# Lambda vectors of a differential attention loaded and reduced in the projection block in place of the attention block

## What was changed

Loads, tiles and semaphores of the lambda computation move from the attention block to the projection block. The loads stand on the same queue, behind x and the projection weights. Multiply and sum stand on VectorE between the second and the third batch of normalisation, the exponential on ScalarE between the second and the third copy of turned rows, subtract and add on VectorE after the last normalisation. `neglam` lives in an outer scope, and GpSimd's wait for it is gone, since the barrier lies between.

```diff
@@ projection block, sync engine
             sp.dma_start(wqkv[:, :], dram["L0_attn_w_qkv"]).then_inc(w_in, 16)
+            for n, name in enumerate(("L0_attn_lambda_q1", "L0_attn_lambda_k1", "L0_attn_lambda_q2",
+                                      "L0_attn_lambda_k2")):
+                sp.dma_start(lamv[:, n, :], dram[name].partition_broadcast(P)).then_inc(lam_in, 16)
             sp.dma_start(ctx_rows[:, :, :], dram["ctx_1024"].rearrange("b k d -> k b d")).then_inc(small_in, 16)
@@ projection block, VectorE
-            ln.vector_norm(dve)
+            ln.vector_norm(dve, (0, 1))
+            dve.wait_ge(lam_in, 64)
+            dve.tensor_tensor(lamp[:, :, :], lamv[:, 0:4:2, :], lamv[:, 1:4:2, :], ALU.mult).then_inc(lam, 1)
+            dve.wait_ge(lam, 1)
+            dve.reduce_sum(lams[:, 0:2], lamp[:, :, :], AX_X).then_inc(lam, 1)
+            ln.vector_norm(dve, (2, 3))
+            dve.wait_ge(lam, 3)
+            dve.tensor_tensor(lams[:, 0:1], lams[:, 3:4], lams[:, 2:3], ALU.subtract).then_inc(lam, 1)
+            dve.wait_ge(lam, 4)
+            dve.tensor_scalar(g.neglam[:, :], lams[:, 0:1], -0.8, None, ALU.add).then_inc(lam, 1)
@@ projection block, ScalarE
-            ln.scalar(act)
+            ln.scalar(act, (0, 1))
+            act.wait_ge(lam, 2)
+            act.activation(lams[:, 2:4], lams[:, 0:2], ACT.Exp).then_inc(lam, 1)
+            ln.scalar(act, (2, 3))
@@ attention block, sync engine
-            for n, name in enumerate(("L0_attn_lambda_q1", "L0_attn_lambda_k1", "L0_attn_lambda_q2",
-                                      "L0_attn_lambda_k2")):
-                sp.dma_start(lamv[:, n, :], g.dram[name].partition_broadcast(P)).then_inc(lam_in, 16)
@@ attention block, VectorE
-            dve.wait_ge(lam_in, 64)
-            dve.tensor_tensor(lamp[:, :, :], lamv[:, 0:4:2, :], lamv[:, 1:4:2, :], ALU.mult).then_inc(lam, 1)
-            dve.wait_ge(lam, 1)
-            dve.reduce_sum(lams[:, 0:2], lamp[:, :, :], AX_X).then_inc(lam, 1)
-            dve.wait_ge(lam, 3)
-            dve.tensor_tensor(lams[:, 0:1], lams[:, 3:4], lams[:, 2:3], ALU.subtract).then_inc(lam, 1)
-            dve.wait_ge(lam, 4)
-            dve.tensor_scalar(neglam[:, :], lams[:, 0:1], -0.8, None, ALU.add).then_inc(lam, 1)
@@ attention block, ScalarE
-            act.wait_ge(lam, 2)
-            act.activation(lams[:, 2:4], lams[:, 0:2], ACT.Exp).then_inc(lam, 1)
@@ attention block, GpSimd
             pool.wait_ge(pc, 2)
-            pool.wait_ge(lam, 5)
```

More of the change, by code:

```diff
@@ L227, in stage_project0 @@
         placed = {n: sc.sem("placed_" + n) for n in ("pool", "act", "act_hi", "dve")}
+        lamv = sc.sb("lamv", [P, 4, HD0])
+        lamp = sc.sb("lamp", [P, 2, HD0])
+        lams = sc.sb("lams", [P, 4])
+        lam_in, lam = sc.sem("lam_in"), sc.sem("lam")
         block = sc.block()
@@ L415, in stage_attention0 @@
             "biased", "max", "shifted", "exp", "sum", "cross_recip", "w_turned", "w_copied", "cross_out", "cross_residual"))
[L416 to L420, removed]
+        neglam = g.neglam
+        (row_in, row_out, turn_in, turn_out, cut, nm, pv, os_, rl, vgs, comb, pc, vzero) = (
             sc.sem(n) for n in (
                 "rows_filled", "rows_read", "turned_filled", "turned_read", "shift_cut", "shift_placed", "pv_done",
-                "acc_copied", "recip_done", "v_placed", "combined", "pool_chain", "v_zeroed", "lam_in", "lam"))
+                "acc_copied", "recip_done", "v_placed", "combined", "pool_chain", "v_zeroed"))
         block = sc.block()
@@ L2191, in decoder @@
                 g.k_tok = s1.sb("k_tok", [P, UNITS, SB, 4 * W0], BF16)
+                g.neglam = s1.sb("neglam", [P, 1])
                 stage_project0(nc, g, dram, out)
```

## The program it belongs to

```python
q, k, v = jnp.split(x @ w_qkv, 3, axis=-1)          # x is normalised; then split into heads
q1, q2 = jnp.split(q, 2, axis=-1)
k1, k2 = jnp.split(k, 2, axis=-1)
a1 = softmax(einsum('bhsd,bhtd->bhst', q1, k1) * scale)
a2 = softmax(einsum('bhsd,bhtd->bhst', q2, k2) * scale)
lam = exp(dot(lambda_q1, lambda_k1)) - exp(dot(lambda_q2, lambda_k2)) + 0.8
a = a1 - lam * a2
out = einsum('bhst,bhtd->bhsd', a, v)               # then a norm per head, and wo
```

## Where the time went without the edit

| | |
|---|---|
| time, median of 3 | 1068.12 us (1065.25 to 1070.79) |
| the profiled execution's own time | 1065.98 us |
| span of the profile | 1064.3 us |
| mean granted clock of TensorE | 0.924 of full |
| busy: TensorE / VectorE / ScalarE / GpSimd | 88% / 73% / 59% / 44% |

### Profiler output for the unedited kernel

One profiled execution on the slowest core, in us unless ns is written; L12 is line 12 of the kernel. 1 busy time (PEld: TensorE's weight loads), 2 busy tenths in 40 slices (PEclk: granted clock), 3 DMA queues, 4 the chain that ended last, 5 costly groups with the idle time before them and its releaser, 6 DMA issues. The chain is left out here.

```text
span 1064.3 us, 21403 instructions
## 1 busy us (share of the span) xinstructions
PE 940.1 (88%) x6146; PEld 489.8 (46%) x6146; DVE 776.3 (73%) x1667; ACT 632.4 (59%) x1564; POOL 467.6 (44%) x719
## 2 busy tenths in 40 slices
PE   3569999999999998789979999999999997878197
PEld 2112233323332334456645555565555554458197
DVE  7788999999999986576665666665666565676564
ACT  3628888888888885222236656556565663345154
POOL 4221454445445553401024545444454454576544
PEclk9758999999999997689989999999999999697598
DMA  4000000000000000076342000000000000000240
GB/s 87 3 12 25 1 2 2 1 0 0 0 0 0 0 0 2 15 293 275 155 130 79 9 6 9 14 5 7 9 10 8 5 2 1 0 1 7 85 127 21
DMA packets 34776, 37.37 MB, mean 35 GB/s; under 512 B 15962, under 2 KB 31622, under 8 KB 33553
## 3 DMA queue, kind: packets, MB, share of 16 engines
q1 hardware_dynamic: 31664, 15.00, 5.5%
q0 software_dynamic: 3040, 21.55, 5.2%
HBM read 15.54 MB, written 21.45 MB: 35 GB/s over the span
## 5 line engine op out<-in xcount | busy, mean ns | idle before, releaser
L676 DVE TENSOR_REDUCE a_nmax<-a_rows 128x2 f32<-128x1024 f32 x256 | 299.2, 1218 | 14.6 <-PE a_rows L518 11.4
L815 ACT ACTIVATE a_probs<-a_turned 128x512 f32<-128x512 f32 x512 | 269.7, 603 | 43.8 <-PE a_turned L540 42.1
L1304 POOL TENSOR_TENSOR a_prob<-a_prob,a_rinv 128x256 f32<-128x256 f32 (+3 forms) x128 | 159.4, 1253 | 165.4 <-DVE a_rinv L1503 164.9
L1496 DVE TENSOR_REDUCE a_nmax<-a_score 128x2 f32<-128x256 f32 (+3 forms) x128 | 105.5, 825 | 114.3 <-PE a_score L1349 110.3
L1446 ACT ACTIVATE a_prob<-a_score,a_nmax 128x128 f32<-128x128 f32 (+3 forms) x256 | 132.7, 523 | 82.5 <-DVE a_nmax L1496 78.3
L540 PE MATMUL a_turned<-a_q,a_qk 32*128 32x512 bf16 x512 | 137.2, 391 | 6.1 <-ACT a_probs L815 4.4
L503 PE MATMUL a_acc<-a_probs,a_vg 128*32 128x512 f32 x1024 | 139.0, 615 | 0.8 <-ACT a_probs L815 0.7
L518 PE MATMUL a_rows<-a_qk 32*128 32x512 bf16 x512 | 111.9, 401 | 13.2 <-DVE a_nmax L676 6.2
L540 PEld LDWEIGHTS a_turned<-a_q,a_qk 32*128 32x128 bf16 x512 | 35.2, 91 | 152.9 <-ACT a_probs L815 129.2
L1346 PE MATMUL a_score<-a_k_s,a_q_s 64*128 64x384 f32 (+3 forms) x512 | 103.7, 481 | 1.9 <-ACT a_prob L1446 1.3
L1509 DVE COPY a_pt<-a_turn 128x128 f32<-128x128 f32 (+3 forms) x224 | 92.4, 447 | 3.5 <-PE a_turn L1360 3.4
(11 more groups left out here) (333 smaller groups left out, 1576.8 us busy)
## 6 DMA issues: line engine op xcount, KB each, us to landing
xs_sorted<-m_blank POOLq DMA_DIRECT2D x9, 1935.0 KB, 6.8
m_m_w<-L_ffn_w SPq DMA_DIRECT2D x8, 512.0 KB, 7.8
c_xs<-xs_sorted SPq DMA_DIRECT2D x23, 129.0 KB, 2.1
a_wq<-L_attn_Wq SPq DMA_DIRECT2D x32, 64.0 KB, 2.1
g_X<-x SPq DMA_DIRECT2D x4, 256.0 KB, 3.8
g_m_wgu<-L_ffn_gate_up_proj SPq DMA_DIRECT2D x8, 128.0 KB, 2.7
g_m_wdn<-L_ffn_down_proj SPq DMA_DIRECT2D x8, 64.0 KB, 2.5
m_m_b<-L_ffn_b POOLq DMA_DIRECT2D x1, 512.0 KB, 4.8
```

Of the source, the lines that this page charges most:

```text
L676: dve.tensor_reduce(nmax[i % 2][:, p // 2, (p % 2) * 2:(p % 2) * 2 + 2], rows[n % 2][:, :, :], AX_X, ALU.max, negate=True).then_inc(row_ou ...
L815: act.activation(probs[:, (tb % 2) * 4 + j, :], turned[n % 3][:, :], ACT.Exp, scale=float(HD0) ** -0.5).then_inc(turn_out, 1)
L1304: pool.tensor_tensor(pr, pr, spread(rinv[:, t % RING, :], 2, width), ALU.mult).then_inc(scl, 1)
L1496: dve.tensor_reduce(nmax[:, t % RING, :], score[t % 2][:, :, 0:width], AX_X, ALU.max, negate=True).then_inc(mx, 1)
```

## Forecast, written ahead of the run

The prediction took the chain at the attention block's start, VectorE's copy behind the lambda wait and steps, as the bound. Its terms, -4.7 + 0.3 = -4.4 us, led from 1068.1 to 1063.7 us, range 1060.3 to 1066.8 us.

## Measured

Run time went down by 0.53%.

The changed kernel takes 1060.28 us (median of 11 runs, 1058.59 to 1063.65), the kernel before 1066.88 us in the same comparison (1063.34 to 1070.79). The ratio is 0.9947, 95% interval 0.9929 to 0.9964: 5.7 us faster, between 3.8 and 7.6 us. In a second comparison the changed kernel took 1059.97 us and the kernel before 1069.58 us, ratio 0.9915 (0.9879 to 0.9952). The profiled execution took 1059.66 us.

What follows compares the result with a forecast made beforehand.

Steps and rivals of the forecast that it cites:

- The gain of 4.7 us: Head of the attention block: without wait and lambda steps, VectorE's copy starts near 49.85 us instead of 54.58 us.
- The cost of 0 to 0.5 us in the projection block: Multiply and sum delay the third normalisation batch, partly hidden; subtract and add fit idle time; likeliest 0.3 us.
- The sum of -4.4 us: Whole kernel: -4.7 us at the attention block's head plus 0.3 us in the projection block, or 0.4%.
- no later place where the gain is lost: After the attention block's head: no later meeting point where other work would hold the end, so all 4.7 us count.
- The range and the bound: Whole kernel: 1060.3 to 1066.8 us; the forecast gain of 0.4% lies just inside the bound of 0.5%.
- The likeliest case: Whole kernel: time within 0.5% of before, chance 0.61, against 0.35 for faster and 0.04 for slower.
- The feared other side: Attention block's copy stays at 54.6 us, late lambda transfers hold the third normalisation batch about 1 us: 1069 us; slower 0.04.

## Afterwards

### Why the prediction was right, and what its sum left out

**The main cause.** The change is faster because VectorE no longer stands behind a transfer when the attention block begins. VectorE executes in order, and ahead of its first copy of turned queries and keys it waited for four small transfers that were issued at the start of the same block, and then did the four lambda steps. The copy began 4.81 us after TensorE had finished the turn; now it begins 0.03 us after it. About 3.9 us of that are the wait and 0.9 us the steps, which stood behind it. Three runs show that the place of this wait is the cause. With only the transfers issued one block sooner and all arithmetic left in place, the copy followed the turn by 0.04 us and the kernel took 0.994 of the time before. With transfers and arithmetic left in the block, but VectorE's steps behind its first copy and row maxima, the copy also followed by 0.04 us, and the ratio was 0.9936. With only the wait put back into the changed kernel, the copy stood 3.88 us behind the turn again, and the gain was gone (ratio 1.003). By the ratios that is some 9 us for a head 3.8 us later; what goes beyond the head is taken up under "What stays open".

**The gain of 4.7 us: right.** It was read as the distance from the end of the turn to the copy, and the traces give 4.78 us.

**The cost of 0 to 0.5 us in the projection block: right.** Multiply and sum, priced at 0.45 us, took 0.28 us, and pushed the third batch of normalisation back by 0.19 us (16.18 to 16.37 us). About 0.1 us of them hides, since normalisation waits out GpSimd's memset in either kernel: the longest of the sixteen took 3.69 us before and 3.63 us after, with medians of 0.34 us. That agrees with the Trainium skill, "SBUF — State Buffer", section "Who interferes with whom", which says that VectorE in its two-port modes and GpSimd contend for a port pair, and that one of them blocks for the other's whole instruction. Subtract and add cost nothing. In the first profile the block ended another 0.2 us later, with TensorE's clock lower (0.65 against 0.82 between 20 and 48 us); in a second profile, at 0.86, the cost was 0.2 us in all.

**The sum of -4.4 us, and no later place where the gain is lost: right for the head, incomplete for the time.** At ScalarE's first exponential of scores, some 70 us into the kernel, the changed kernel is 4.3 us ahead in one profile and 4.6 us in another, and from 94 to 401 us, with the clock at full, the kernel before and the changed one take the same time to 0.1 us. The interval of the measured 5.7 us (3.8 to 7.6) holds the forecast; that of a second comparison of the same kernels (0.9879 to 0.9952, some 5 to 13 us) does not. What the sum left out is the scatter of TensorE's clock in the stretches around the changes of block. In one profile of the changed kernel the granted clock averaged 1.00 between 73 and 87 us, in another of the same kernel 0.59: 3.2 us gained over the kernel before in the first, 0.9 us lost in the second. In the cross attention of the second layer two kernels that differ only in the head (only the transfers moved; only the wait put back) lost 3 and 5 us, at a mean clock of 0.70 and 0.68 against 0.72. Each term of such a sum can be right to a tenth, and one execution still ends several us beside it.

**The range and the bound.** The median of 1060.28 us lies at the very edge of the range that was given (1060.3 to 1066.8 us), while the ratio applied to the 1068.1 us from which the prediction started gives 1062.5 us, well within it. That the absolute time still falls on the edge is luck: the scatter of the clock was in no term of the sum. The likeliest case, a change of up to 0.5%, was missed by a hair: 0.53%, with an interval that reaches to both sides.

**The feared other side did not come.** The prediction's way to a slower kernel was that the block's first VectorE instructions come late whatever they are, and that late transfers hold up the normalisation. The first instructions of the block are not late in themselves, and the lambda transfers are in before VectorE asks for them: its multiply follows the eighth normalisation without a gap.

**What stays open.** With the wait put back into the changed kernel the median was 1070.6 us, 0.3% over the kernel before, though the head was 0.5 us sooner; five of twelve runs took 1062.7 to 1066.0 us, and seven 1069.1 to 1074.5 us. The one profile, of the longest of them, shows the loss in stretches with the clock partly at half. Without the wait the medians lie 1 to 5 us lower than the shift of the head gives; with the wait once or twice, 1 to 5 us higher. Part of this goes with the clock: over the 99 runs whose span and mean granted clock are on record, one common slope, with a level of its own for each kernel, gives 0.18 us more span for each us at half clock (an estimate). With that taken out, the changed kernel gains 4.8 us in the second comparison and the kernel with the wait put back twice loses 4.1 us, close to their heads (4.6 us gained, 4.4 us lost); the transfers moved alone gain 4.1 us and VectorE's steps moved alone 6.3 us (heads 5.1 and 3.9 us), each within about 2 us. With the wait put back once 1.4 us are still lost, and 1.9 us when TensorE works through it, each within 1.3 us, where the heads gained 0.5 and 1.2 us. So the wait may also change how often the clock is at half later on, and 2 to 3 us of the wait put back once are not explained by the mean clock. Filling that wait with TensorE work changed nothing in the median (ratio 1.0023), putting it back twice came to 1.0048, and no run shows the mechanism.

### What to carry to other kernels

An engine that executes in order should not meet a fresh transfer ahead of its first work in a block, however small the data: issue such loads a block sooner, or place their use behind work that is ready. Price it by the gap between the end of the producer and the start of the consumer (4.8 us here), not by the steps in between, which were 0.9 us of it. And when a change is worth less than about 0.5%, compare the same instruction in both traces up to the first stretch where the clock differs; beyond it the difference tells of that execution.

### What was not expected of the hardware

- Four transfers of eight numbers each, spread to 128 partitions, cost VectorE 3.17 us from the end of the last issue (50.49 us) to its first step (53.66 us); with the wait doubled, 3.16 us passed from the end of the fourth issue (50.90 us) to the sync engine's next one (54.06 us). The Trainium skill, "DMA: Bandwidth & Descriptors", section "Anatomy of one DMA — SWDGE (gpsimd) path", puts the fixed cost of a transfer on GpSimd's path at about 2.0 us; on the sync engine's queue the rows here are over a microsecond longer.
- The same kernel had its clock at half until about 73 us in one execution and until about 85 us in another (mean granted clock 1.00 and 0.59 between 73 and 87 us). The Trainium skill, "TensorE: Matmul & The Clock Gate", section "What's actually happening", says that the moment of the rise differs from run to run, and that its cost may be left out of a model at under 1% of a span. The traces agree that it differs, though by 11 to 12 us where the page gives half a microsecond to either side, and they agree with the size (a few us of 1060); but that is as large as the whole change here.
